# Moving 28 list scatters into the experts' first pass, and computing the router with tokens on partitions

## What was changed

The router's product is turned round: the normalised tokens are the stationary side and `wr_sb` moves, so that the logits arrive with tokens on partitions, in the layout that VectorE reads. The bias comes from one more product, of a matrix of ones with `br_rows`, whose first row holds the bias four times and whose other rows are zero. The copy on ScalarE and the four transposes of the logits are gone, and the logits alternate between two banks. The load of the bias now waits for a memset on GpSimd.

For the last 7 of 16 chunks (`n >= BOTH`) `mix` scatters only the first choices. The 28 scatters of their second choices are issued by GpSimd in `experts`, one behind every second tile of the first pass. The list loads wait for the other 100; those of the second pass also for these 28.

```diff
+BOTH = 9
-        br_sb = sb("br_sb", [E, 1])
+        br_rows = sb("br_rows", [P, TILES, E])
-        by_expert = sb("by_expert", [E, TB])
-        ps_r = bank("ps_r")
-        ps_l = bank("ps_l")
+        ps_l = [bank(f"ps_logits{i}") for i in range(2)]
...
-            sp.dma_start(br_sb[:, :], br.rearrange("(e a) -> e a", a=1)).then_inc(weights_in, 16)
+            sp.wait_ge(br_clear, 1)
+            sp.dma_start(br_rows[0:1, :, :], br.rearrange("(a e) -> a e", a=1).unsqueeze(1).broadcast_to([1, TILES, E])
+                         ).then_inc(weights_in, 16)
...
+            nc.gpsimd.memset(br_rows[:, :, :], 0.0).then_inc(br_clear, 1)
...
-                for i in range(TOP):
+                for i in range(TOP if n < BOTH else 1):
                     for j in range(n * TILES, (n + 1) * TILES):
                         pool.indirect_dma_start(
...
-            act.wait_ge(weights_in, 3 * 16)
...
-                if 1 <= n <= NB:
-                    act.wait_ge(routed, n)
-                    if n > 1:
-                        act.wait_ge(logits_turned, n - 1)
-                    nc.scalar.activation(by_expert[:, :], ps_r[0:E, :], ACT.Identity,
-                                         bias=br_sb[:, 0:1]).then_inc(by_expert_made, 1)
...
             def route(n):
                 pe.wait_ge(turned_copied, units(n, True) + 2)
-                if n >= 1:
-                    pe.wait_ge(by_expert_made, n)
-                for a in range(CC):
-                    last = nc.tensor.matmul(ps_r[0:E, :], wr_sb[:, a, :], xt[:, a, :], start=(a == 0),
-                                            stop=(a == CC - 1))
-                last.then_inc(routed, 1)
-
-            def turn_logits(n):
-                pe.wait_ge(by_expert_made, n + 1)
-                if n >= 1:
-                    pe.wait_ge(logits_read, n)
+                if n >= 2:
+                    pe.wait_ge(logits_read, n - 1)
+                nc.tensor.matmul(ps_l[n % 2][:, 0:TILES * E], ones_f[:, :],
+                                 br_rows[:, :, :].rearrange("p j e -> p (j e)"), start=True, stop=False,
+                                 skip_group_check=True)
                 for j in range(TILES):
-                    last = nc.tensor.transpose(ps_l[:, j * E:(j + 1) * E], by_expert[:, j * P:(j + 1) * P],
-                                               ident[0:E, 0:E])
-                last.then_inc(logits_turned, 1)
+                    for a in range(CC):
+                        last = nc.tensor.matmul(ps_l[n % 2][:, j * E:(j + 1) * E], xt[:, a, j * P:(j + 1) * P],
+                                                wr_sb[:, a, :], start=False, stop=(a == CC - 1),
+                                                skip_group_check=True)
+                last.then_inc(logits_made, 1)
...
+SECOND = [j for j in range(BOTH * TILES, NT)]
...
             sp.wait_ge(slots_made, NB)
-            sp.wait_ge(listed_rows, 16 * NT * TOP)
-            for s in range(LISTS):
-                load(s)
-            for s in range(LISTS, TILE_COUNT):
+            sp.wait_ge(listed_rows, 16 * (NT * TOP - len(SECOND)))
+            for s in range(TILE_COUNT):
+                if s == PASS_TILES:
+                    sp.wait_ge(second_listed, 16 * len(SECOND))
                 load(s)
...
+            def list_second(k):
+                j = SECOND[k]
+                pool.indirect_dma_start(
+                    list_dram[:, :], bass.IndirectOffsetOnAxis(ap=slots[:, j, TOP - 1:TOP], axis=0),
+                    entry[:, j, TOP - 1, :], None).then_inc(second_listed, 16)
...
                 elif ahead < TILE_COUNT:
                     gather_first_half(ahead)
+                if s % 2 == 0 and s // 2 < len(SECOND):
+                    list_second(s // 2)
```

More of the change, by code:

```diff
@@ L1105, in mix @@
         xn_made = sem("xn_made3")
-        routed = sem("routed")
-        by_expert_made = sem("by_expert_made")
-        logits_turned = sem("logits_turned")
+        br_clear = sem("br_clear")
+        logits_made = sem("logits_made")
         logits_read = sem("logits_read")
@@ L1319, in _ @@
                 normal, m = n < NB, n - 2
-                logits = ps_l[:, 0:TILES * E].rearrange("p (j e) -> p j e", e=E)
+                logits = ps_l[m % 2][:, 0:TILES * E].rearrange("p (j e) -> p j e", e=E)
                 if normal:
@@ L1336, in _ @@
                 if m >= 0:
-                    dve.wait_ge(logits_turned, m + 1)
+                    dve.wait_ge(logits_made, m + 1)
                     gate_best(0, logits)
@@ L1525, in _ @@
                     route(n - 1)
-                    turn_logits(n - 1)
 def tiles_by_expert(nc, dve, step, numbers, counts, row_of, expert_of, space):
@@ L1627, in experts @@
         list_in = [sem(f"list_in{u}") for u in range(LISTS // 2)]
+        second_listed = sem("second_listed")
         gathered = [sem(f"gathered{u}") for u in range(ROWBUFS)]
```

## The computation

```python
x = x + attention(layernorm(x))            # x: (4, 2048, 256), so 8192 tokens
xf = layernorm(x).reshape(-1, 256)
logits = xf @ Wr + br                      # Wr: (256, 8)
topk_w, topk_idx = top_k(logits, 2)
topk_w = softmax(topk_w)
gate = sum(one_hot(topk_idx, 8) * topk_w[..., None], axis=1)
h = relu(einsum('th,ehf->etf', xf, W1) + b1[:, None, :])    # W1: (8, 256, 512)
y = einsum('etf,efh->eth', h, W2) + b2[:, None, :]          # W2: (8, 512, 256)
x = x + einsum('te,eth->th', gate, y)
```

## The kernel as it stood

| | |
|---|---|
| time, median of 3 runs | 2666.83 us (2664.6 to 2673.4) |
| profiled execution's own time | 2660.48 us |
| its span | 2658.8 us |
| TensorE busy | 2356.7 us (89%) |
| VectorE busy | 2044.3 us (77%) |
| ScalarE busy | 1581.8 us (59%) |
| GpSimd busy | 824.5 us (31%) |
| share of the chain that ended last, the list scatters (L1189) | 3% |

### One profiled run, no edit

The page is one execution under the profiler, slowest core; times in us unless marked ns, Lnnn a source line. Parts: engine busy times, 40 slices in busy tenths (PEclk is TensorE's granted clock), DMA queues, the critical chain, the costliest instruction groups (busy, mean ns, idle before and its releaser), DMA issues. The chain is left out here.

```text
span 2658.8 us, 48214 instructions
## 1 busy us (share of the span) xinstructions
PE 2356.7 (89%) x15842; PEld 1342.6 (50%) x15842; DVE 2044.3 (77%) x5000; ACT 1581.8 (59%) x2716; POOL 824.5 (31%) x1132
## 2 busy tenths in 40 slices
PE   6786699999999999999999999998879379999998
PEld 6675233333343333333333333333256168998897
DVE  3785988988989899888889988993068557777776
ACT  3663177776777777766777777777745234444443
POOL 1444021121122112112112112112137755566554
PEclk7998599999999999999999999999989689999999
DMA  3777824135045045044144144101099323333332
GB/s 136 260 267 222 118 45 76 41 60 119 30 63 89 28 65 89 28 64 76 42 63 74 45 65 73 45 8 31 21 296 281 115 89 114 107 105 109 111 110 71
DMA packets 147718, 256.02 MB, mean 96 GB/s; under 512 B 72968, under 2 KB 92042, under 8 KB 139157
## 3 DMA queue, kind: packets, MB, share of 16 engines
q1 hardware_dynamic: 114544, 164.96, 28.0%
q0 software_dynamic: 29904, 80.65, 9.2%
q10 hardware_dynamic: 3028, 7.33, 1.7%
HBM read 147.65 MB, written 107.76 MB: 96 GB/s over the span
## 5 line engine op out<-in xcount | busy, mean ns | idle before, releaser
L865 ACT ACTIVATE prob<-ps_s 128x512 f32<-128x512 f32 (+5 forms) x1620 | 1078.5, 714 | 464.8 <-PE ps_s L963 462.2
L888 DVE TENSOR_REDUCE maxes<-ps_m 128x2 f32<-128x1024 f32 x768 | 914.1, 1222 | 112.6 <-PE ps_m L1004 109.3
L963 PE MATMUL ps_s<-q_st,k_st 50*128 50x512 f32 (+3 forms) x2560 | 605.4, 409 | 78.9 <-ACT prob L865 56.9
L1004 PE MATMUL ps_m<-k_st,q_st 48*128 48x512 f32 (+3 forms) x2560 | 605.1, 444 | 75.2 <-DVE maxes L888 39.6
L814 POOL TENSOR_SCALAR_AFFINE_SELECT prob<-prob 128x256 f32<-128x256 f32 x512 | 203.2, 406 | 1341.8 <-ACT prob L865 1211.9
L984 PE MATMUL ps_o<-prob,v_sb 128*17 128x512 f32 (+3 forms) x5120 | 606.7, 547 | 1.4 <-ACT prob L865 0.7
L1004 PEld LDWEIGHTS ps_m<-k_st,q_st 48*128 48x128 f32 x2560 | 273.6, 192 | 531.2 <-DVE maxes L888 261.3
L892 DVE CUSTOM_DVE_ANT_0 junk<-ps_m,causal 128x128 f32<-128x128 f32 (+3 forms) x1024 | 453.0, 484 | 47.6 <-PE ps_m L1004 45.9
L963 PEld LDWEIGHTS ps_s<-q_st,k_st 50*128 50x128 f32 x2560 | 316.6, 188 | 299.9 <-ACT prob L865 222.0
L1741 ACT ACTIVATE h_hi<-ps_turned 128x512 fp32r<-128x512 f32 x142 | 84.9, 598 | 213.9 <-PE ps_turned L1856 212.4
L94 PE MATMUL ps_out<-experts_hi,h_lo 128*128 (+1 forms) x568 | 171.6, 302 | 0.1
(11 more groups left out here) (187 smaller groups left out, 3065.8 us busy)
## 6 DMA issues: line engine op xcount, KB each, us to landing
parts_dram<-parts SPq DMA_DIRECT2D x64, 512.0 KB, 3.8
q_st<-parts_dram SPq DMA_DIRECT2D x84, 256.0 KB, 8.9
k_st<-parts_dram SPq DMA_DIRECT2D x84, 256.0 KB, 18.2
v_dram<-v_out SPq DMA_DIRECT2D x16, 544.0 KB, 5.5
xin<-in_L_attn_x SPq DMA_DIRECT2D x16, 512.0 KB, 6.0
ffn_raw<-in_L_ffn_W POOLq DMA_DIRECT2D x32, 256.0 KB, 5.2
y_dram<-y_sb SPq DMA_DIRECT2D x64, 128.0 KB, 2.0
split_hi<-ffn_hi POOLq DMA_DIRECT2D x16, 512.0 KB, 3.2
```

Source lines behind the costliest of these rows:

```text
L865: last_exp = nc.scalar.activation(prob[:, at:at + n, lo:TB], bank[:, 0:n, lo:TB], ACT.Exp, scale=DH ** -0.5)
L888: return nc.vector.tensor_reduce(maxes[:, 2 * pair:2 * pair + 2, qt, kc], bank[:, :, :], AX.X, ALU.max)
L963: mm = nc.tensor.matmul(ps_s[k % 2][:, i, lo:TB], k_st[half(h % 2, ROWS), w % BUFS, h // 2, kt * P:(kt + 1) * P], q_st[half(h % 2, ROWS), ...
L1004: mm = nc.tensor.matmul(ps_m[slot][:, i, 0:wide], q_st[half(i, STACK), w % BUFS, pair, qt * P:(qt + 1) * P], k_st[half(i, STACK), w % BUFS ...
```

## Measured

Change in run time: -1.0%.

The changed kernel takes 2644.61 us (median of 6 executions, 2633.99 to 2652.63) against 2667.72 us of the kernel before (6 executions, 2662.85 to 2673.4): 23.1 us less, ratio 0.9899 with a 95% interval of 0.9867 to 0.9932. Two later comparisons of the same two kernels gave 0.9843 (0.9803 to 0.9883) and 0.9897 (0.9862 to 0.9932). Over all executions timed in this study the medians are 2642.5 us (16 of the changed kernel) and 2671.9 us (71 of the kernel before, two that fell in the chip's slow state left out), 29 us apart.

The account below looks back on a forecast made before the run. GpSimd's list scatters were taken to bound the kernel at the seam between mix and experts. 2666.8 less 34 us saved there plus 1 us for scatters returned in the first pass gave 2634 us, range 2625 to 2644 us.

Parts of the forecast that it names:

- the work put back: First pass of experts: the 28 scatters return as 36 us of GpSimd work over 55 tiles, priced at 0 to 2 us.
- the main cause: Seam between mix and experts: GpSimd's list scatters pile up at 1.28 us each; removing 28 takes 36 us from that queue.
- when the last slots come: Router in mix: expected about 1 us a chunk shorter, or at worst equal, moving the floor set by the last slots.
- What ends the queue: End of mix: the scatters set the end again, at 2096 to 2100 us, saving 32 to 36 us, say 34.
- the 32 us that I had named for chunks at their old pace: End of mix: last slots plus four scatters, 2095.2 + 5.1 = 2100.3 us, limit the saving to 32 us.
- The way to a loss that I named: First pass: GpSimd's added work stops gathers and scatters, all 36 us come back, about 2672 us; chance of slower 0.02.
- VectorE's table: At the seam: the table, done at 2107.4 us, still lies ahead of the first expert instruction at 2109 us.

## Looking back

### Why the prediction was right, and which of its terms were off

The forecast was 34 us at the seam less 1 us for the work put back, 2634 us. Measured were 2644.6 us in the comparison that it was made for, 23 us saved and 0.6 us above the upper end of the range of 2625 to 2644 us, and 2642.5 us over all executions of the changed kernel, 29 us saved. The ratio of 0.9899, taken on the 2666.8 us that the forecast started from, is 2639.9 us and inside the range. The direction and the main cause were right; two terms were off by a few us each: when the last slots come, and what the work put back costs.

**Main cause, right.** GpSimd's list scatters come one per 1.27 us, eight per chunk of 8.8 us, so they pile up: before the change the last slots were known 164.7 us after the start of the mix stage and the last scatter began at 200.6 us. With 28 scatters fewer it began at 169.7 us, and the experts' first VectorE instruction (that stretch is called the seam here) moved from 210.5 to 179.4 us, 31.1 us. With the scatters moved and the old router kept it came at 179.7 us and the ratio was 0.9897; with the new router and all scatters left in place it came at 209.9 us and the ratio was 0.9979. The gain is that of the scatters, not the router.

**What ends the queue, half right.** I expected the scatters to set the end at 32 to 36 us saved, since the router would bring the last slots forward, by about 1 us a chunk. TensorE's part did shrink, from 3.00 to 1.93 us a chunk, and chunks ran every 7.6 us where they had taken 8.8. The step that failed is the one from there to the slots: I treated the pace of the chunks as TensorE's work alone, at its full clock. DMA was already at a full busy share in this stage (1.01 to 1.02 in the middle windows of the kernel before, too), and with faster chunks it couldn't keep up. VectorE waited 11.7 us in seven waits for the stores of earlier rows, TensorE in turn was idle for 5.8 us in eleven chunks, and its granted clock, 1.00 there before the change, had a mean of 0.88, which costs about 12 us of the 101 us. Chunks took mostly 9 to 10 us, one 11.6 us, where the new router alone needs 7.6 us, and in the profile beside the result the last slots came at 164.7 us, not a microsecond earlier: the saving was the 32 us that I had named for chunks at their old pace. In two further profiles they came at 156.3 and 160.6 us, with the seam at 171.0 and 175.4 us, the idle time nearly the same (5.8 and 6.1 us) and the mean clock at 0.96 and 0.91: the clock is what varies. That DMA starts it was tested: with four of the sixteen 1 MB weight loads taken out of the stage (and 36 scatters moved instead of 28) the waits for stores vanished, all but one of the last eleven chunks kept their 7.6 us, the mean clock was 0.98, and the last slots came at 149.2 us. With the old router the same deferral left them at 164.0 us. What makes the clock fall in this stage stays open.

**The work put back, a little too cheap, and the cost isn't where I looked.** I priced 28 scatters in the first pass at 0 to 2 us, as GpSimd had idle time there. Tile by tile they cost nothing: the last tile's bias comes 506.9 us after the experts' start with and without them. But the kernel ended 13.9 instead of 11.0 us behind it, 2.9 us that I had not foreseen. They lie in GpSimd's DRAIN at the end of its program, 6.91 us long instead of 2.74 us; 1.3 us less idle time ahead of it makes up for part. Why it grew is open. The reserve that the forecast read from GpSimd's idle time is real and not large: with each of the 28 scatters issued twice the last tile came 13.8 us later, and GpSimd's waits for others in the middle of the first pass fell from 33.9 to 9.8 us. The way to a loss that I named, the added work stopping the pass, lies between 28 and 56 scatters.

**VectorE's table, right.** I had it done a little ahead of the first expert instruction. It ended 2.4 us ahead.

**Chance in the time.** The profile beside the result saved 31.1 us at the seam and lost 2.9 us at the end, yet its span was only 17.1 us shorter, as its mix stage began 11.2 us later with the same instructions ahead of it. In three profiles of the changed kernel mix began at 1924, 1942 and 1946 us, in two of the kernel before at 1930 and 1936 us. The mean granted clock of attention goes with it, from 0.972 in the profile where mix began first to 0.955 where it began nearly last. A comparison of six executions each is therefore uncertain by about 0.3% (0.9867 to 0.9932), and the repeated ones gave 41 and 27 us. That 2644.6 us came out so near the forecast is in part luck: the terms that were off are of the size of this spread. A range of 10 us on either side was narrow for that.

### What to carry to other kernels

Where a queue on one engine has fallen behind, work taken from it is worth its full length only up to the next thing that ends last. Move it, then ask what comes next: here that was the producer of the slots, and behind it DMA and TensorE's granted clock. This stage, with its DMA at a full busy share, gave back 0 to 8 us at the last slots for a router that was 1.2 us a chunk faster; where a stage looks like that, look at the volume first. When a load is deferred, look which small transfers then stand behind it, as the last scatter (6.66 instead of 2.28 us) and the first gather (6.57 instead of 2.70 us) did. Compare stretches counted from their own start rather than spans when the stage ahead of them varies, and read the mean granted clock of each stretch beside its waits: here the waits alone put the three profiles in the wrong order. A cost that no tile shows can lie in the last instruction of an engine's program.

### What was not expected of the hardware

- The time of one kernel goes with the granted TensorE clock of the execution. Over 65 executions of the kernel before, the mean granted clock ran from 0.929 to 0.947 and the time from 2692 down to 2657 us; a least-squares line through them has -1.9 us per 0.001 of clock, with a correlation of -0.95. Attention, where TensorE is busy 92% of the time, carries much of it: the start of mix lay between 1924 and 1946 us in the fourteen profiles, with a correlation of -0.99 to the mean clock between 300 and 1920 us (0.972 to 0.955).
- Eight products with a moving side of 8 columns leave 16 pairs of weight load and product (two for each f32 product), which start 112 ns apart (1.93 us in all, the last one 0.26 us long), while 8 transposes with 128 moving columns start 114 ns apart (1.07 us, the last one 0.27 us): the moving side hardly matters here, and a 128-column load is common to both. By the Trainium skill, "TensorE: Matmul & The Clock Gate", section "LDWEIGHTS (loading the stationary operand)", a load takes its columns over 1.2 in ns, 107 ns here; the spacing in the trace agrees within 7%.
- The last scatter of mix ends at 2112.35 us by its row, and its data have landed at 2113.50 us, 2.28 us after its start (2111.22 us). The Trainium skill, "Perfetto Trace Analysis", section "DMA Instruction — SWDGE (GPSIMD)", says that the row ends when the descriptors are written and not when the data have moved; the trace agrees, and with DMA full the distance grew: 6.66 us from the start to the landing.
- At a full busy share (1.00 to 1.02 in windows of 20 us) DMA moved 241 to 284 GB/s in the middle of mix in the changed kernel and 266 to 290 GB/s in the kernel before. In the changed kernel it moved 372 GB/s between 1960 and 1980 us, at a share of 0.96 and with three list scatters beside it. What makes the difference wasn't tested.
- GpSimd's DRAIN at the end of its program takes 2.74 us with all list scatters in mix, 4.37 us with 16 of them moved into the first pass, 6.91 us with 28 and 6.74 us with 36, the same to 0.01 us in every profile of a kind. The last DMA's data had landed 0.4 us before it began in each of the two kernels compared. Its cause is open.
- TensorE's granted clock fell for parts of mix in the changed kernel (mean 0.88 over 101 us of the first profile), with TensorE busy 94% of that stretch, and stayed at 1.00 with the old router, where TensorE was busy 91% (87.6 of 96.6 us). In three profiles of the same kernel it cost 4 to 12 us.
